# The bonus term of an RWKV block: r times k on GpSimd, u in the head-sum matrix, and a new step order

### What is the reference?

```
xa = ln(x);  sx = shift(xa) - xa
t  = tanh((xa + sx*maa_x) @ maa_w1)               # five ranks of 32
xw, xk, xv, xr, xg = xa + sx*(maa_j + t_j @ maa_w2[j])
w  = exp(-exp(decay + tanh(xw @ td_w1) @ td_w2))
r, k, v = xr @ Wr.T, xk @ Wk.T, xv @ Wv.T;  g = silu(xg @ Wg.T)
for each token:                                   # per head, state s is 8 x 8
    out = einsum('bhi,bhij->bhj', r, u*(k v^T) + s)
    s   = k v^T + w*s
x1 = x + (groupnorm(out)*g) @ Wo.T
x  = x1 + sigmoid(xr2 @ Wfr.T) * (relu(xk2 @ Wfk.T)**2 @ Wfv.T)   # xk2, xr2 from ln(x1)
```

### What does the change do?

`u` no longer multiplies `r*k`. ScalarE makes, once per item, two copies of the 128x128 head-sum matrix whose rows are scaled by `u` (`headsum_u`), and TensorE uses them as the weights of the head sum. GpSimd computes `r*k` from the SBUF copies of r and k, in place of VectorE's step from PSUM. The banks of r are now free when ScalarE has copied r, and `a_rank1` and `a_proj_g` wait for that. The ticks of all steps on all four engines are new.

```diff
+        headsum_u = sb("headsum_u", [P, HALVES, P])
...
@@ a_rank1 (TensorE)
-                    pe.wait_ge(a_ruk, count(n - 1, 2, 1))
+                    pe.wait_ge(a_r, count(n - 1, 2, 1))
@@ a_proj_g (TensorE)
-                    pe.wait_ge(a_ruk, count(n, 2, 2))
+                    pe.wait_ge(a_r, count(n, 2, 2))
@@ a_headsum (TensorE)
+                pe.wait_ge(a_hu, count(n, 2, h + 1))
                 pe.wait_ge(a_ruk, count(n, 2, h + 1))
...
-                mm(in_bank_a[f"ds{h}"][:, :], K_("headsum"), ruk[:, h, :]).then_inc(a_ds, 1)
+                mm(in_bank_a[f"ds{h}"][:, :], headsum_u[:, h, :], ruk[:, h, :]).then_inc(a_ds, 1)
@@ ScalarE
+            def a_bonus_weights(n, c):
+                act.wait_ge(consts_loaded, 16)
+                act.wait_ge(wa_valid, count(n, 1, 1))
+                act.wait_ge(a_ds, count(n - 1, 2, 2))
+                for h in range(HALVES):
+                    act.activation(headsum_u[:, h, :], K_("headsum"), ACT.Copy, scale=A_("u", h, 1)).then_inc(a_hu, 1)
             def a_receptances(n, c, h):
+                act.wait_ge(a_ruk, count(n - 2, 2, 2))
@@ GpSimd
+            def a_ruk_(n, c, h):
+                pool.wait_ge(a_k, count(n, 2, h + 1))
+                pool.wait_ge(a_ds, count(n - 1, 2, h + 1))
+                pool.wait_ge(a_r, count(n, 2, h + 1))
+                pool.tensor_tensor(ruk[:, h, :], r_sb[:, c, h, :], k_sb[:, c, h, :], ALU.mult).then_inc(a_ruk, 1)
@@ VectorE
-            def a_ruk_(n, c, h):
-                dve.wait_ge(a_k, count(n, 2, h + 1))
-                dve.wait_ge(a_ds, count(n - 1, 2, h + 1))
-                dve.wait_ge(a_r, count(n, 2, h + 1))
-                dve.scalar_tensor_tensor(ruk[:, h, :], in_bank_a[f"r{h}"][:, :], A_("u", h, 1), k_sb[:, c, h, :],
-                                         ALU.mult, ALU.mult).then_inc(a_ruk, 1)
@@ the ticks, for example around the bonus
-                (2595, a_proj_g, 1), (2630, a_headsum, 0), (2658, a_headsum, 1), (4579, c_center, 0),
+                (2605, a_proj_g, 1), (2652, a_headsum, 0), (2726, a_headsum, 1), (4473, c_center, 0),
...
-                (2092, a_mix, MG, 0), (2105, a_mix, MG, 1), (2251, a_ruk_, 0), (2448, a_ruk_, 1), (2647, a_gate_, 0),
-                (2662, a_bonus_, 0), (2732, a_bonus_, 1), (2796, a_gate_, 1), (3067, b_out, 0), (4030, b_out, 1),
+                (2121, a_mix, MR, 1), (2173, a_mix, MG, 0), (2236, a_mix, MG, 1), (2674, a_gate_, 0),
+                (2693, a_bonus_, 0), (2717, a_gate_, 1), (2774, a_bonus_, 1), (3522, b_out, 0), (4092, b_out, 1),
...
+                (2547, a_ruk_, 0), (2665, a_ruk_, 1), (5591, c_rstd_), (5696, c_before, 0), (5749, c_before, 1),
...
-            opening_dve = ((0, decay2_lo), (765, rank2_lo), (1047, rank2_l1_lo),)
+            opening_dve = ((81, rank2_lo), (848, rank2_l1_lo), (941, decay2_lo),)
```

More of the change, by code:

```diff
@@ L218, in build @@
         a_k, a_v, a_r, a_ruk, a_ds, a_bonus = map(sem, ("a_k", "a_v", "a_r", "a_ruk", "a_ds", "a_bonus"))
+        a_hu = sem("a_hu")
         a_thg, a_gate_done = map(sem, ("a_thg", "a_gate_done"))
@@ L408, in _ @@
                     sp.sem_inc(wa_front_valid, TILES)
-                    sp.wait_ge(a_ruk, count(s, 2, 2))
+                    sp.wait_ge(a_hu, count(s, 2, 2))
                     sp.wait_ge(a_m, count(s, 10, 10))
@@ L664, in _ @@
             plan_pe = (
[L665 to L669, removed]
@@ L670, in _ @@
-                (2044, a_rank2_g, 1), (2161, a_proj_r, 0), (2308, a_proj_r, 1), (2499, a_proj_g, 0),
-                (2595, a_proj_g, 1), (2630, a_headsum, 0), (2658, a_headsum, 1), (4579, c_center, 0),
-                (4594, c_center, 1), (4705, c_variance), (5008, c_rstd_spread, 0), (5040, c_rstd_spread, 1),
-                (5079, c_out_proj, 0), (5104, c_out_proj, 1), (5477, c_transpose, 0), (5513, c_transpose, 1),
-                (5610, c_ffn_key, 0), (5613, c_ffn_key, 1), (5627, c_ffn_gate, 0), (5641, c_ffn_gate, 1),
@@ L675, in _ @@
-                (5732, c_ffn_value, 0), (5746, c_ffn_value, 1),
-                *at(b_spread, 2259, 2277, 2290, 2334, 2395, 2535, 2606, 2657, 2662, 2754, 2763, 3078, 3281, 3311, 3347, 3529),
-                *at(b_reduce, 2679, 3042, 3604, 3767),
+                (926, a_transpose, 0), (970, a_transpose, 1), (1027, a_rank1, 0), (1033, a_rank1, 1),
+                (1387, a_rank2_w, 0), (1402, a_rank2_w, 1), (1409, a_rank2_k, 0), (1517, a_rank2_k, 1),
+                (1556, a_rank2_v, 0), (1585, a_decay1), (1643, a_rank2_v, 1), (1833, a_proj_k, 0),
@@ new lines, in _ @@
+                (1857, a_decay2, 0), (1872, a_decay2, 1), (1951, a_proj_k, 1), (1993, a_rank2_r, 0),
+                (2029, a_rank2_r, 1), (2072, a_proj_v, 0), (2129, a_proj_v, 1), (2259, a_rank2_g, 0),
+                (2301, a_rank2_g, 1), (2358, a_proj_r, 0), (2460, a_proj_r, 1), (2550, a_proj_g, 0),
+                (2605, a_proj_g, 1), (2652, a_headsum, 0), (2726, a_headsum, 1), (4473, c_center, 0),
+                (4690, c_center, 1), (4806, c_variance), (5208, c_rstd_spread, 0), (5220, c_rstd_spread, 1),
@@ L678, in _ @@
+                (5250, c_out_proj, 0), (5312, c_out_proj, 1), (5492, c_transpose, 0), (5542, c_transpose, 1),
+                (5630, c_ffn_key, 0), (5647, c_ffn_key, 1), (5699, c_ffn_gate, 0), (5720, c_ffn_gate, 1),
+                (5737, c_ffn_value, 0), (5754, c_ffn_value, 1),
+                *at(b_spread, 2411, 2459, 2462, 2474, 2598, 2640, 2672, 2691, 2736, 2768, 2979, 3218, 3286, 3444, 3525, 3757),
+                *at(b_reduce, 2673, 3492, 3785, 3904),
             )
@@ L876, in _ @@
             plan_act = (
[L877 to L886, removed]
@@ L887, in _ @@
-                (5750, c_sigmoid, 1),
-                *at(b_init, 2490, 2540, 2550, 2657, 2718, 2722, 2734, 2817, 2840, 2910, 2917, 3045, 3242, 3680, 3765, 3810),
+                (155, a_sums), (273, a_squares), (1021, a_norm), (1072, a_shift_row), (1096, a_affine, 0),
+                (1120, a_affine, 1), (1210, a_tanh, 0), (1213, a_ranks_hi, 0), (1226, a_tanh, 1),
+                (1265, a_ranks_hi, 1), (1728, a_bonus_weights), (1819, a_decay_tanh), (1980, a_decay_hi),
+                (2230, a_decay_exp, 0), (2288, a_decay_exp, 1), (2376, a_keys, 0), (2379, a_keys, 1),
@@ new lines, in _ @@
+                (2423, a_values, 0), (2439, a_values, 1), (2478, a_receptances, 0), (2516, b_decay, 0),
+                (2615, a_receptances, 1), (2710, a_gate, 0), (2728, a_gate, 1), (2944, b_decay, 1),
+                (4733, c_centred, 0), (4790, c_squares, 0), (5008, c_centred, 1), (5024, c_squares, 1),
+                (5129, c_var_eps), (5207, c_root_sq, 0), (5269, c_root_sq, 1), (5315, c_root_sq, 2),
+                (5458, c_shift_row), (5462, c_sums), (5518, c_sq_sums), (5586, c_norm), (5593, c_affine, 0),
@@ L889, in _ @@
+                (5624, c_affine, 1), (5631, c_relu_, 0), (5644, c_square_relu, 0), (5652, c_relu_, 1),
+                (5653, c_square_relu, 1), (5697, c_sigmoid, 0), (5755, c_sigmoid, 1),
+                *at(b_init, 2525, 2595, 2626, 2642, 2671, 2688, 2704, 2718, 2783, 2830, 2846, 3494, 3520, 3622, 3688, 3877),
             )
@@ L906, in decay2_hi @@
                 act.copy(wd_other, raw_wd[:, 2 * C:LAYERS * 2 * C]).then_inc(wd_hi, 1)
-            opening_act = ((0, rank2_hi), (882, decay2_hi), (1050, rank2_l1_hi), (1196, constants_r),)
+            opening_act = ((454, decay2_hi), (553, rank2_hi), (1091, rank2_l1_hi), (1221, constants_r),)
             run_slots(act, plan_act, opening_act)
@@ L973, in _ @@
             plan_pool = (
[L974 to L979, removed]
+                (709, a_rstd_), (1220, a_before, 0), (1224, a_before, 1), (1610, a_mix_add, MW, 0),
+                (1998, a_mix_add, MW, 1), (2049, a_mix_add, MK, 0), (2182, a_mix_add, MK, 1),
+                (2284, a_mix_add, MV, 0), (2323, a_mix_add, MV, 1), (2374, a_mix_add, MR, 0), (2400, a_values_lo, 0),
+                (2461, a_mix_add, MR, 1), (2479, a_values_lo, 1), (2515, a_mix_add, MG, 0), (2516, a_mix_add, MG, 1),
+                (2547, a_ruk_, 0), (2665, a_ruk_, 1), (5591, c_rstd_), (5696, c_before, 0), (5749, c_before, 1),
+                *at(b_product, 2708, 2762, 2781, 2785, 2862, 2935, 3032, 3527, 3712, 3736, 3752, 3801, 3809, 3962, 4004, 4044),
             )
@@ L1158, in _ @@
             plan_dve = (
-                (934, a_xx_, 0), (961, a_xx_, 1), (1079, a_ranks_lo, 0), (1117, a_ranks_lo, 1), (1396, a_mix, MW, 0),
-                (1405, a_mix, MW, 1), (1424, a_mix, MK, 0), (1426, a_mix, MK, 1), (1558, a_mix, MV, 0),
-                (1586, a_mix, MV, 1), (1614, a_decay_lo), (1871, a_mix, MR, 0), (1906, a_mix, MR, 1),
-                (2092, a_mix, MG, 0), (2105, a_mix, MG, 1), (2251, a_ruk_, 0), (2448, a_ruk_, 1), (2647, a_gate_, 0),
-                (2662, a_bonus_, 0), (2732, a_bonus_, 1), (2796, a_gate_, 1), (3067, b_out, 0), (4030, b_out, 1),
@@ L1164, in _ @@
[L1164 to L1168, removed]
@@ L1169, in _ @@
-                (5755, c_output, 1),
```

(15 more changed lines are left out.)

### What did one profiled run look like?

The page is one execution under the profiler, slowest core; times in us unless marked ns, Lnnn a source line. Parts: engine busy times, 40 slices in busy tenths (PEclk is TensorE's granted clock), DMA queues, the critical chain, the costliest instruction groups (busy, mean ns, idle before and its releaser), DMA issues.

```text
span 1041.0 us, 15178 instructions
## 1 busy us (share of the span) xinstructions
PE 892.0 (86%) x3680; PEld 488.4 (47%) x3680; DVE 859.6 (83%) x1221; ACT 538.5 (52%) x1542; POOL 674.5 (65%) x649
## 2 busy tenths in 40 slices
PE   1677889999999999999999999999999999986545
PEld 0233335555545454554555454545555554544333
DVE  2259799898989999898989998998999898988222
ACT  4343446465555555564645655555656464351422
POOL 2357777676858777686768686776877685854101
PEclk9998889999999999999999999999999999998777
DMA  8221313221412213134213142131322121301010
GB/s 255 68 73 27 80 23 86 58 65 39 106 39 78 62 46 93 46 95 124 68 38 104 38 126 57 45 92 46 83 60 67 44 74 38 85 0 41 0 42 20
DMA packets 64705, 68.42 MB, mean 66 GB/s; under 512 B 15384, under 2 KB 48664, under 8 KB 64160
## 3 DMA queue, kind: packets, MB, share of 16 engines
q1 hardware_dynamic: 64672, 68.06, 24.9%
HBM read 26.37 MB, written 9.15 MB: 34 GB/s over the span
## 4 chain that ended last, share of the span: by engine, by line
PE 67%; issue 11%; DVE 11%; ACT 4%; POOL 3%; DMA 1%; SPq 1%; DVEq 0%; ACTq 0%; POOLq 0%
PE bank L428 66%; DVE S L1082 3%; DVE a_in L1067 2%; POOL c_two L944 2%; DVE gate L1053 2%; ACT xc L857 1%; DVE x L1128 1%; ACT k_sb L791 1%; DVE xf L1034 1%; PE bank L644 1%; DMA rS<-weights 1%; DMA v_stack<-lo 1%; POOL rS L971 0%; ACT unused L710 0%; POOL lo L956 0%
## 5 line engine op out<-in xcount | busy, mean ns | idle before, releaser
L971 POOL TENSOR_TENSOR rS<-S,r_sb 128x512 f32<-128x512 f32 x256 | 327.7, 1302 | 124.8 <-DVE S L1082 122.8
L1082 DVE TENSOR_TENSOR_SCAN S<-bank,a_in 128x512 f32<-128x512 f32 x256 | 307.3, 1210 | 1.8 <-issue 0.2
L428 PE MATMUL bank<-xf,wa 128*128 128x512 f32 x576 | 279.3, 608 | 9.2 <-DVE xf L1034 2.9
L950 POOL TENSOR_TENSOR xf<-xf,xa 128x512 f32<-128x512 f32 x160 | 187.2, 1184 | 65.9 <-DVE xf L1034 65.1
L1067 DVE TENSOR_TENSOR a_in<-bank,k_sb 128x504 f32<-128x504 f32 x256 | 170.9, 668 | 48.5 <-PE bank L428 48.3
L428 PE MATMUL bank<-v_stack,kr 128*128 128x512 f32 x256 | 155.4, 607 | 29.8 <-DVE a_in L1067 21.6
L428 PEld LDWEIGHTS bank<-xf,wa 128*128 128x128 f32 x576 | 105.3, 192 | 114.9 <-issue 93.5
L1034 DVE TENSOR_TENSOR xf<-bank,sx 128x512 f32<-128x512 f32 x160 | 104.6, 682 | 24.3 <-PE bank L428 24.3
L428 PEld LDWEIGHTS bank<-v_stack,kr 128*128 128x128 f32 x256 | 49.6, 194 | 85.8 <-DVE a_in L1067 48.4
L428 PE MATMUL bank<-t_stack,w 98*128 98x512 f32 x160 | 69.3, 501 | 18.2 <-DVE gate L1053 10.7
L428 PE MATMUL bank<-rS,kc 128*32 128x512 f32 x512 | 78.2, 687 | 0.6 <-POOL rS L971 0.6
(11 more groups left out here) (98 smaller groups left out, 1483.9 us busy)
## 6 DMA issues: line engine op xcount, KB each, us to landing
t_stack<-hi SPq DMA_DIRECT2D x128, 64.0 KB, 2.0
v_stack<-hi SPq DMA_DIRECT2D x32, 256.0 KB, 3.7
v_stack<-lo SPq DMA_DIRECT2D x32, 256.0 KB, 4.2
x_in<-x SPq DMA_DIRECT2D x8, 512.0 KB, 3.4
x<-x SPq DMA_DIRECT2D x8, 512.0 KB, 3.6
t_stack<-lo SPq DMA_DIRECT2D x64, 64.0 KB, 2.0
layer_out<-x SPq DMA_DIRECT2D x8, 512.0 KB, 2.9
x_in<-layer_out SPq DMA_DIRECT2D x8, 512.0 KB, 3.8
```

The costliest lines, as they stand in the source:

```text
L428: return pe.matmul(o, l, r, start=start, stop=stop, skip_group_check=True)
L950: pool.tensor_tensor(o, o, xa[:, h, :, 1:], ALU.add).then_inc(a_xf, 1)
L971: pool.tensor_tensor(rS[:, i % 8, :], S[:, i % 4, :], r_sb[:, c, i // HS, :], ALU.mult).then_inc(b_rS, 1)
L1082: dve.tensor_tensor_scan(S[:, i % 4, :], bank_w[:, :], a_in[:, i % 4, :], 0.0, ALU.mult, ALU.add).then_inc(b_S, 1)
```

### How long did it take before?

| | |
|---|---|
| median of three runs | 1044.11 us |
| the profiled execution, its own time | 1043.02 us |
| its span in the trace | 1041.0 us |
| TensorE matmul busy | 892.0 us (86%) |
| VectorE busy | 859.6 us (83%) |
| GpSimd busy | 674.5 us (65%) |
| ScalarE busy | 538.5 us (52%) |
| mean granted TensorE clock | 0.951 |

### What did the forecast say?

TensorE and VectorE were taken as nearly full together, with TensorE's idle time, some 50 us over 16 items, as the most to gain. Two thirds of VectorE's 24 us saving gave 1044 - 16 = 1028 us, range 1010 to 1049 us.

### Did it help?

The edit hardly moved the run time (+0.45%).

The changed kernel took 1047.66 us (median of 11 runs, 1043.67 to 1052.16) against 1044.11 us before (11 runs). The ratio is 1.0045, with a 95% interval from 1.0024 to 1.0066: 0.45% slower, where 1028 us was forecast. The profiled execution took 1052.16 us, the longest of the 11; the other ten are at 1043.67 to 1050.52 us.

What follows compares the result with a forecast made beforehand.

Steps and rivals of the forecast that it cites:

- the sum 1044 - 16: Whole kernel: the time before, 1044 us, less 16 us of VectorE's saving returned, giving 1028 us.
- nothing for the ends of the span: Start and end of the kernel's span: no gain or loss was counted there.
- A VectorE with 1.5 us less should return most of its saving, two thirds of 24 us, 16 us in all: VectorE, steady state: two steps of 746 ns leave, 1.5 us per item or 24 us; two thirds, 16 us, is gained.
- TensorE waits for the gate step, and a freer order around it returns time: TensorE, second head sum's bank: it waits 38.4 us for VectorE's gate step; a freer order helps return VectorE's saving.
- If GpSimd delays products and head sum, 1063 us: GpSimd, between scan and reduction: 1.2 of its added 2.5 us per item costs 19 us; slower by over 0.5%: chance 0.19.

### Why was the prediction wrong?

The forecast was 1028 us, 1.5% faster, with a range of 1010 to 1049 us; the kernel took 1047.66 us, 0.45% slower than the 1044.11 us before. That lies just inside the range, but on the other side of the time before, and an outcome within 0.5% had been given a chance of 0.13. Two things of about the same size cancelled: the change saved 26 us, and jumps back that had become expensive took 29.5 us.

**The main cause of the outcome: VectorE waits about 4.7 us for its instructions at each of five jumps back.** Each engine executes the middle of its list as a loop, six times over. The changed kernel has 15 fewer VectorE instructions ahead of the loop, so the loop body lies elsewhere in VectorE's instruction list. VectorE then stands idle for 4.5 to 4.9 us at the head of the loop after each jump back, with no wait that the trace shows, and the queue that brings instructions moves 25 more packets (47 against 22). The same kernel with 30 waits on a value already reached ahead of its loop, which move the loop body by 15 instructions to its old place, took 1018.19 us: the gaps cost 29.5 us, or 5.9 us each. The kernel before, with 482 such waits that move its loop body 241 instructions later, got five gaps of its own of 4.8 to 4.9 us, 27 more such packets, and 1085.57 us, of which about 7 us are the waits' own delay of the first item. A gap costs more than it lasts: TensorE stands with it (4.1 us in the one looked at) and is granted 0.66 of full speed in the 5 us after it, where the kernel with the moved loop was granted 1.00 around the same jump back.

The Trainium skill, in the page "Runtime: NRT & Kernel Launch", section "Instruction fetch mechanics", says that an engine keeps only two blocks of instructions, filled in sequence, and that a jump to a target outside them stalls until the block has been fetched. The gaps, their place and the extra packets agree. The Trainium skill gives a block there as 16 KiB or 256 instructions. The kernel before got its gaps where its jump into the loop stood at 574 = 318 + 256, which agrees as well. But the Trainium skill doesn't tell which of these two neighbouring places pays. Counted from the start of the built list, the free loop body (334 to 666) and the dear one (319 to 641) lie in the same two blocks of 256. They would differ in this if further instructions stood ahead of the built list, and no run here shows that. Where between the two places the gaps begin wasn't measured.

**The step that failed: the sum 1044 - 16 had the saving as its only term, with "nothing for the ends of the span" and no term for the loop.** It took the order of steps, their durations and their waits for all that a slot costs, and left out that VectorE's instructions have to be brought again at a jump back. The runs show 29.5 us for that in its place. No row of the kernel before shows this cost, because there it is nil. The ends weren't nothing either. In the changed kernel with its loop moved to the old place, the first item's outputs were read 7.6 us later than before (the first `y_sb`, at 104.1 in place of 96.5 us). The stretch from there to the last item's outputs was 32.2 us shorter. Taken one after the other, the runs give 1044.1 - 5.7 (order) - 20.5 (bonus) + 29.5 (five jumps back) = 1047.4 us; each term is a difference of two neighbouring runs, so they add up to the result by construction, and it is their signs and sizes that count.

**"A VectorE with 1.5 us less should return most of its saving, two thirds of 24 us, 16 us in all": right in direction, and too low.** In the new order, and without the gaps, the kernel took 1038.70 us with the bonus on VectorE and 1018.19 us with it on GpSimd. That is 20.5 us, or 1.28 of the 1.49 us per item, and with the new order's 5.7 us it makes 26 us where 16 were forecast. With the bonus on VectorE, TensorE also waited 10.8 us ahead of the head sum for VectorE's product, and not at all with it on GpSimd. How much of the 20.5 us is this wait, the earlier release of r's banks or VectorE's shorter work wasn't separated.

**"TensorE waits for the gate step, and a freer order around it returns time": half right.** Before, TensorE waited 38.4 us for it. With the new order alone none of this wait is left, and yet the kernel took 1038.70 us, only 5.7 us less: TensorE waited for other steps of VectorE in its place. The larger gain came only with the bonus moved as well. The bonus move alone, in the old order, took 1068.56 us, 24 us more.

**"If GpSimd delays products and head sum, 1063 us": not what made the changed kernel slow, but near what the old order would have brought.** With the move alone, at 1068.56 us, the mix step ahead of the gate waited longer for GpSimd and ran longer, and the gate and the second head sum came later. In the new order GpSimd's extra 40 us of busy time did no such harm: VectorE's waits for that input of the mix were 21.1 us with the product on GpSimd and with it on VectorE.

### What carries over to other kernels?

Where an engine's instruction list has a loop of some hundred instructions, look at the head of the loop after any edit, at once: idle time put down to issue there, once per jump back and not on first entry, and more packets on an instruction queue, are the signs of a loop body that lies badly, and a few cheap waits ahead of the loop tell it (here 30 waits gave 29.5 us). Until such a loop body is excluded, a small win or loss of a reordered or trimmed kernel says little about the edit. A wait that an edit removes is not yet time won: 38.4 us of waits went with the new order, and 5.7 us of time. And moving a step to another engine is to be judged with the order fitted to it: the same move gave 20.5 us in one order and cost 24 us in another.

### What did the runs show of the hardware?

- The place of a loop body of 323 to 333 VectorE instructions decided whether each jump back was free (loop body starting at 334 or 335 of the built list) or cost 4.5 to 4.9 us of idle VectorE (319 and 575). Entry from above was free in the changed kernel (0 us at 199.51 us).
- Five jumps back brought 25 more packets and 0.21 MB, which is 5 packets and 42 KB each: about twice the loop body, if an instruction has the 64 bytes that the Trainium skill gives in "Vector Engine (DVE) Microarchitecture Reference", section "Instruction fetch and dispatch (NX sequencer)" (an estimate of 323 x 64 = 21 KB). Which instructions the packets held, the trace doesn't show.
- A wait on a value already reached isn't quite free: 482 of them, two to an instruction, kept VectorE idle for 24.3 us, an estimate of 0.10 us for each of the 241 instructions.
- TensorE was granted 0.66 of full speed in the 5 us after a gap in which it was busy for 2.27 of 6 us, and 1.00 around the same jump back without the gap.
